# Chunk 0's tokens enter the PSUM groups by fp32 transposes that open them

## The diff under test

The four zero products that opened the groups go, and 13 products of `keep_busy` stand in their place. The eight products of x by the identity are issued as transposes, the first of each group with `start=True`, and all eight stand ahead of `l0_hidden(0)`. Two more products of `keep_busy` stand between the transposes and `l0_hidden(0)`, and two between `l0_hidden(0)` and `first_adapted()`.

```diff
@@ -409,7 +409,7 @@
                 for n in tiles:
                     for k in range(KB):
                         mm = pe.matmul(l0_first[n][:, k * P:(k + 1) * P], xs[:, 0, k, n * P:(n + 1) * P], ident[:],
-                                       start=False, stop=False)
+                                       start=(k == 0), stop=False, is_transpose=True)
                     if n == NT - 1:
                         mm.then_inc(first_x, 1)
 
@@ -461,13 +461,13 @@
 
 
             pe.wait_ge(warm_ready, 1)
-            for n in range(NT):
-                pe.matmul(l0_first[n], warm[:], warm[:, 0:1].to_broadcast([P, D]), start=True, stop=False)
+            keep_busy(13)
             pe.wait_ge(ident_ready, 1)
             pe.wait_ge(x_landed[0], 16)
-            first_tokens(range(TPB))
+            first_tokens(range(NT))
+            keep_busy(2)
             l0_hidden(0)
-            first_tokens(range(TPB, NT))
+            keep_busy(2)
             first_adapted()
             l0_hidden(1)
             keep_busy(2)
```

## The program it belongs to

```python
def _L0_cond_ref(hidden_states, language_ids, W1, b1, W2, b2, gamma, beta):
    w1 = W1[language_ids]
    w2 = W2[language_ids]
    h = jnp.einsum('bsh,bha->bsa', hidden_states, w1) + b1[language_ids][:, None, :]
    h = jax.nn.relu(h)
    adapted = jnp.einsum('bsa,bah->bsh', h, w2) + b2[language_ids][:, None, :]
    x = hidden_states + adapted
    mean = jnp.mean(x, axis=-1, keepdims=True)
    var = jnp.mean(jnp.square(x - mean), axis=-1, keepdims=True)
    normed = (x - mean) * jax.lax.rsqrt(var + LN_EPS)
    return normed * gamma[language_ids][:, None, :] + beta[language_ids][:, None, :]
...
x = x + _L0_cond_ref(x, itok_B_0_8, L0_cond_W1, ...)
x = x + _L1_cond_ref(x, itok_B_0_2, ...)   # expert and shared gated FFN, mixed by a gate
x = x + _L2_cond_ref(x, itok_B_0_7, ...)   # one indexed 256x256 product
x = x + _L3_cond_ref(x, itok_B_0_7, ...)   # FFN of 1024 hidden units
```

## The kernel as it stood

| | before |
|---|---|
| device time, median of 3 runs | 388.86 us (388.81 to 389.17) |
| the profiled execution: its time, its span | 389.12 us, 387.0 us |
| granted TensorE clock over the span | 1.0 |
| TensorE busy (matmul) | 381.4 us, 99% |
| VectorE busy | 197.8 us, 51% |
| ScalarE busy | 171.2 us, 44% |
| GpSimd busy | 107.7 us, 28% |

### Profiler output for the unedited kernel

How to read it: one execution, slowest core, us unless ns; L and a number is a source line. 1 busy time by engine, 2 the same in 40 slices (tenths; PEclk the granted TensorE clock), 3 DMA queues, 4 the chain that set the end, 5 groups by cost and what they waited for, 6 DMA issues and landing times.

```text
span 387.0 us, 4802 instructions
## 1 busy us (share of the span) xinstructions
PE 381.4 (99%) x1712; PEld 312.4 (81%) x1712; DVE 197.8 (51%) x310; ACT 171.2 (44%) x257; POOL 107.7 (28%) x78
## 2 busy tenths in 40 slices
PE   8999999999999999999999999999999999999996
PEld 6687787787888888888888888888888888888884
DVE  2864774365957566475433233585533332345522
ACT  3784745562254333554323432574333243454542
POOL 0575533744980999702000000500200000000000
PEclk9999999999999999999999999999999999999999
DMA  6965223100340222000100000000100000000101
GB/s 217 352 206 191 85 81 91 49 24 26 98 132 30 84 81 56 1 0 17 39 0 2 0 0 2 0 0 3 55 0 2 0 0 2 0 0 2 54 0 54
DMA packets 10455, 19.69 MB, mean 51 GB/s; under 512 B 3650, under 2 KB 4802, under 8 KB 10434
## 3 DMA queue, kind: packets, MB, share of 16 engines
q1 hardware_dynamic: 10288, 18.89, 15.0%
q10 hardware_dynamic: 146, 0.52, 0.4%
HBM read 17.31 MB, written 2.10 MB: 50 GB/s over the span
## 4 chain that ended last, share of the span: by engine, by line
PE 95%; DVE 1%; SPq 1%; DMA 1%; issue 1%; ACT 0%; DVEq 0%
PE ps L384 30%; PE ps L386 30%; PE ps L385 30%; PE ps L452 1%; PE ps L398 1%; DVE z L799 1%; SPq L239 1%; DMA l0c<-l_c 1%; PE ps L438 1%; PE ps L427 0%; PE ps L421 0%; PE ps L486 0%; PE ps L411 0%; PE ps L492 0%; PE ps L487 0%
## 5 line engine op out<-in xcount | busy, mean ns | idle before, releaser
L849 DVE TENSOR_TENSOR hid<-ps,hid 128x512 f32<-128x512 f32 x64 | 44.2, 690 | 92.4 <-PE ps L386 82.3
L713 ACT ACTIVATE hh<-hid 128x512 fp32r<-128x512 f32 x64 | 40.5, 632 | 97.9 <-DVE hid L849 97.9
L857 DVE TENSOR_TENSOR hl<-hid,hh 128x512 fp32r<-128x512 f32 x64 | 55.1, 861 | 35.9 <-ACT hh L713 35.4
L709 ACT ACTIVATE hid<-ps 128x512 f32<-128x512 f32 x64 | 38.1, 596 | 53.0 <-PE ps L386 51.6
L951 DVE TENSOR_TENSOR hl<-hid,hh 128x512 fp32r<-128x512 f32 x32 | 23.3, 727 | 38.8 <-ACT hh L743 38.8
L384 PE MATMUL ps<-x1h,eh 128*128 128x512 f32 x96 | 37.6, 392 | 0.0
L736 ACT ACTIVATE hid<-ps,l3b 128x512 f32<-128x512 f32 x32 | 22.1, 690 | 34.8 <-PE ps L386 33.4
L386 PE MATMUL ps<-x1l,eh 128*128 128x512 f32 x96 | 37.4, 390 | 0.0
L385 PE MATMUL ps<-x1h,el 128*128 128x512 f32 x96 | 37.4, 390 | 0.0
L385 PE MATMUL ps<-x1h,sl 128*128 128x512 f32 x96 | 37.4, 390 | 0.0
L386 PE MATMUL ps<-x1l,sh 128*128 128x512 f32 x96 | 37.4, 390 | 0.0
(11 more groups left out here) (137 smaller groups left out, 762.5 us busy)
## 6 DMA issues: line engine op xcount, KB each, us to landing
raw<-l_e SPq DMA_DIRECT2D x16, 384.0 KB, 3.1
raw<-l_s SPq DMA_DIRECT2D x8, 384.0 KB, 3.0
out<-xs SPq DMA_DIRECT2D x8, 256.0 KB, 2.1
raw<-l_w SPq DMA_DIRECT2D x8, 224.0 KB, 2.4
xs<-x SPq DMA_DIRECT2D x3, 512.0 KB, 5.2
z<-x_tok SPq DMA_DIRECT2D x3, 512.0 KB, 7.1
xs<-x ACTq DMA_DIRECT2D x1, 512.0 KB, 3.3
g0s<-g SPq DMA_DIRECT2D x1, 512.0 KB, 6.3
```

The costliest lines, as they stand in the source:

```text
L709: act.activation(hid[:, s % 2], up[s % 2][:, 0], ACT.Gelu_apprx_tanh).then_inc(l1_gelu, 1)
L713: act.activation(hh[:, slot(i, s)], hid[:, s % 2], ACT.Copy).then_inc(l1_hi, 1)
L849: dve.tensor_tensor(hid[:, s % 2], up[s % 2][:, 1], hid[:, s % 2], ALU.mult).then_inc(l1_mul, 1)
L857: dve.tensor_tensor(hl[:, slot(i, s)], hid[:, s % 2], hh[:, slot(i, s)].bitcast(F32), ALU.subtract).then_inc(l1_split, 1)
```

## On the chip

Run time stayed within half a per cent, up by 0.25%.

| | before | after |
|---|---|---|
| device time, median of 11 runs | 388.98 us (388.80 to 389.33) | 389.90 us (389.45 to 390.77) |
| ratio to before | | 1.0025, 95% interval 1.0017 to 1.0033 |
| span of the profiled execution | 387.0 us | 388.4 us |
| TensorE busy | 381.4 us | 383.1 us |
| VectorE busy | 197.8 us | 197.8 us |

The kernel became slower: the medians differ by 0.92 us, and the ratio of 1.0025 stands for 0.25%. The instructions of VectorE, ScalarE, GpSimd and of the queues are the same and in the same order; only TensorE's differ, and only in the first 10 us.

The account below looks back on a forecast made before the run. The prediction took TensorE to bound the kernel. A first adapter product 1.1 us later, less 0.5 us given back before the second, made +0.6 us: 389.5 us, range 388.8 to 390.5.

Parts of the forecast that it names:

- TensorE bounds the kernel and a shift passes through: Whole kernel: TensorE is 95% of the chain of waits, so a shift of the prologue reaches the end nearly one for one.
- The adapter's first product comes 1.1 us later, at about 7.2 us: Prologue: 26 zero records and eight transposes ahead of the adapter's first product start it near 7.2 us instead of 6.14.
- Half a microsecond is given back between the adapter's two products: Between the adapter's products: the second waits only for the first ReLU, starting 0.5 us after the first's end, not 1.0.
- The way to the other side: Prologue: denser zeros bring full speed earlier, the first product starts at its weights' landing, only 0.5 us saving remains: 388.4 us.
- The sum: Whole kernel: 1.1 us later first product less 0.5 us given back makes +0.6 us; 389.5 us predicted.
- the three cases: Device time against before: faster by over 0.2% (chance 0.05), within 0.2% (0.53), slower by over 0.2% (0.42).

## Afterwards

### Why the prediction was right in its direction and mechanism, and where its sizes were off

The main cause of the measured outcome: the change puts more TensorE work ahead of the adapter's first product than the wait for its weights can hide. In the two profiled executions that product started at 7.60 us instead of 6.14, held by TensorE's own queue of zeros and transposes instead of by the DMA. With the added zeros alone on the kernel before, the median span rose from 387.1 to 388.4 us; with 8 instead of 13 products of zeros at the start of the changed kernel it fell from 388.1 back to 387.1 us; with the transposes alone on the kernel before it was 387.05 us, no loss. So the products of zeros cost the time, and the transposes don't. Of the 1.46 us in the profiled pair about 0.4 are not the added work: there TensorE went over to its faster pace at 5.50 us after the change and at 4.67 us before it.

**TensorE bounds the kernel and a shift passes through.** Right. In the profiled executions of before, after and the five experiments, layer 1's first product started between 15.00 and 16.27 us, and from there to the end of the span it was always 372.0 to 372.1 us.

**The adapter's first product comes 1.1 us later, at about 7.2 us.** Right in kind, its size hangs on the moment at which TensorE's pace doubles. The forecast took that moment, 4.67 us, from one trace of before. Its own terms add up to 7.2 to 7.5 us for that moment, and it took the lower end. In the changed kernel's trace the starts of weight loads stand 0.21 us apart until 5.5 us and 0.11 after that. The run without zeros between the adapter's products has the same program up to the first product; there the spacing falls at 4.0 us and the first product starts at 6.89 instead of 7.60. A rise 1.5 us earlier brought it 0.71 us forward, about half of it, as half pace should. For a rise at 4.67 this gives 7.60 - 0.83 / 2 = 7.2 us, the forecast. The term was thus 0.4 us too small for the profiled execution, because a varying moment was taken as fixed. For the execution of median span, 388.1 us, it missed by less: less 372.0 us and 8.67 us the span puts the first product near 7.4 us, an estimate. The Trainium skill, in TensorE: Matmul & The Clock Gate, Part 1, says that the transition varies from run to run, by 500 ns either way; these traces agree that it varies, but show a wider spread, which is what counts here: from 3.9 to 6.5 us in five executions with ordinary products alone up to there.

**Half a microsecond is given back between the adapter's two products.** This is the step that missed. With the identity products out of the way the second product waits for ReLU, as forecast, but the saving is 0.2 us and not 0.5. The distance from the first product's start to the second's went from 8.15 - 6.14 = 2.01 us to 9.35 - 7.60 = 1.75, only 0.26 less: ScalarE begins the first ReLU at 8.73, 1.13 us into the first product; it takes 0.47 and ends at 9.20, and the second product's first record starts 0.15 us after that. The forecast had the second product 0.5 us behind the first product's end instead of 1.0; measured it is 0.67 us (9.35 - 8.68) instead of 0.93 (8.15 - 7.22). So it took the old gap 0.07 us too long, and the new one 0.17 too short, as it left out the 0.05 us before ReLU and the 0.15 us behind it and took ReLU's 0.47 us for 0.5. Another 0.06 us is lost on the way to layer 1, 9.35 to 16.27 being 6.92 us and 8.15 to 15.01 being 6.86. The two extra products of zeros between them neither help nor hurt: without them the distance was 1.74 us and the median span 388.2 us against 388.1.

**The way to the other side.** That denser zeros would bring the rise forward and leave 388.4 us was not borne out in any timed run: the changed kernel's fastest execution took 389.45 us. Even with the pace doubled at 4.0 us, in the trace of the changed kernel without zeros between the adapter's products, the first product started at 6.89 and not at 6.1. Nor is there a sign that the denser products bring the rise forward: with them at the start it came at 4.0, 5.5, 6.5 and 7.3 us, with the products of 256 columns at 3.9, 4.67 and 6.6.

**The sum.** Forecast +1.1 - 0.5 = +0.6 us and 389.5; the profiled pair shows +1.46 - 0.20 = +1.26, the median spans about +1.2 - 0.2 = +1.0 (the first term an estimate), and the medians of the times 389.90 - 388.98 = +0.92 us, with 389.90 inside the stated range of 388.8 to 390.5. The likeliest of the three cases was given as a change within 0.2%, with 0.53; the measured 0.25% is just on the slower side of that line, which had 0.42. Both misses of size, a late rise and too large a saving, pointed the same way; together they turn the forecast +0.6 into the +1.0 us of the median spans.

### What to carry to other kernels

Where an engine bounds the kernel, work that only keeps it busy is free up to the moment at which the real work could start, and costs one for one beyond it. Count it in time at the engine's slow pace and against the latest, not the usual, moment at which the pace rises. Where two engines hand over to each other, what removing a filler saves is the old gap less the other engine's whole latency, start delay and release included: here 0.93 - 0.67 = 0.26 us, from taking out a stretch of 1.0 us.

### What the runs showed of the hardware that was not expected

- TensorE's pace doubled at a moment that differed from execution to execution. Each of the seven traces keeps its own list of stretches of granted clock; the first stretch in it, at full clock, begins where the spacing of the records halves. With ordinary products alone, and no gap since 1.09 us, that was at 3.92 us (the added zeros alone), 4.01 (no zeros between the adapter's products), 4.67 (before), 5.50 (after) and 6.48 (ordinary products in place of the transposes). With transposes from 4.67 us on it was at 7.28 us, and with half of them there and then 0.39 us of idling at 6.60. This is the step between the levels of 1.2 and 2.4 GHz as the records show it, an fp32 record of 128 columns each 0.21 us and then each 0.11. The row of the granted clock does not show it: ahead of that first stretch nothing is on record, the row reads 1.00 there, and the mean over the span leaves the slow stretch out. Here it is in the windows of the kernel before (busy us and records of TensorE, weight loads, VectorE, ScalarE and GpSimd, then the granted clock, DMA share, GB/s):

```profile
3.00:4.00 1.00, 1.00 (x4) 0.82 (x3) 0.00 (x0) 0.20 (x1) 0.00 (x0) 1.00 0.50 201
4.00:5.00 1.00, 1.00 (x6) 0.82 (x5) 0.00 (x0) 0.00 (x0) 0.00 (x0) 1.00 0.36 56
```

  The granted clock reads 1.00 in both, while products of 256 columns were running at 0.43 us a record up to 4.67 us and later ones of the same size at 0.22. The pace has to be read from starts of successive records.

- The change moves the kernel's exposure to that moment. Before, the 0.41 us of waiting for the weights takes up much of a late rise, and the 11 times spread over 0.53 us; after, TensorE is never idle ahead of the first product, a late rise enters at half its length, and the 11 times spread over 1.32 us. That the rise makes this spread is borne out by the granted clock of the 11 executions. In the profiled one the full clock lasted 382.3 us from the rise and then fell to half 0.6 us before the end of the span, and the stretch was as long in five of the other six traces (385.7 us in the sixth). So an early rise goes with an early fall and a lower mean: the two executions with a mean of 0.998 had the shortest spans (387.6 and 387.7 us), the seven with 0.999 had 387.9 to 388.4, and the two with 1.000 the longest (388.8 and 388.9). Without the zeros between the adapter's products it was the same: 387.6 to 387.8 us in the five executions with 0.998, 388.6 to 389.2 in the five with 1.000.

- An fp32 transpose of 128x128 takes one record, 0.109 us from start to start (7.06 - 6.19, over eight), and the ordinary fp32 product by the identity two records and 0.22 us (6.31 - 5.42, over four, with the added zeros alone on the kernel before). The Trainium skill, in TensorE: Matmul & The Clock Gate, in its list of terms, calls the transpose mode 4x faster for fp32; here, from start to start, it was 2.0x, and the measurement decides.
